# Two weight transfers issued from ScalarE's queue instead of SyncE's

### What is the reference?

```python
xn = _layernorm(x)                                   # (4, 1024, 128)
q = einsum('btc,chd->bhtd', xn, query_mat)           # k, v likewise, 16 heads of 64
w = softmax(where(causal, einsum('bhtd,bhzd->bhtz', q, k) * 64 ** 0.5, -inf))
attn = einsum('btc,cz->btz', einsum('bhtz,bhzd->bhtd', w, v) heads side by side, linear_m1)
aff = softmax(xn @ Wr + br)                          # 31 experts, the best 3 are kept as gates
routed = sum over e of gates[e] * (gelu(xn @ We1[e] + Be1[e]) @ We2[e] + Be2[e])
shared = gelu(xn @ ws1 + bs1) @ ws2 + bs2
result = x + attn + shared + routed + xn
```

### What was edited?

ScalarE's queue issues the two value transfers right after the first key weights, ahead of its wait for `wr_zero` and of the small transfers `br_rows` and `other`. SyncE's queue issues only the late key and query weights after `wr_raw`.

```diff
@@ sync
             load_weights(sp, 1)
             sp.wait_ge(wr_zero, 2)
             sp.dma_start(wr_raw[:, 0:E], wr).then_inc(wr_in, DMA)
-            for n in range(2, len(WEIGHT_PARTS)):
+            for n in range(4, len(WEIGHT_PARTS)):
                 load_weights(sp, n)
@@ scalar
             act.dma_start(x_sb[:, SLOTS:KT, :], x[:, SLOTS:KT, :]).then_inc(x_in[1], DMA)
             load_weights(act, 0)
+            for n in range(2, 4):
+                load_weights(act, n)
             act.wait_ge(wr_zero, 2)
             act.dma_start(br_rows[:, 0:E], br.rearrange("(a e) -> a e", a=1).to_broadcast([P, E])).then_inc(br_in, DMA)
             act.dma_start(other[:, :], other_bias).then_inc(other_in, DMA)
```

### Where does the old version spend its time?

The page is one execution under the profiler, slowest core; times in us unless marked ns, Lnnn a source line. Parts: engine busy times, 40 slices in busy tenths (PEclk is TensorE's granted clock), DMA queues, the critical chain, the costliest instruction groups (busy, mean ns, idle before and its releaser), DMA issues.

```text
span 193.9 us, 4143 instructions; the slowest of 8 cores (188.3 to 193.9 us)
## 1 busy us (share of the span) xinstructions
PE 181.3 (94%) x1481; PEld 141.1 (73%) x1481; DVE 135.6 (70%) x348; ACT 139.1 (72%) x305; POOL 115.4 (60%) x167
## 2 busy tenths in 40 slices
PE   6667999999999999999999999999999999978982
PEld 2447776777668688888787878887898868656771
DVE  2880959998776667886786958866384954775474
ACT  3481189894877988849989668898976987288640
POOL 8449502959998865500790498506880098889820
PEclk9995589999999999999999999999999999999998
DMA  4430599590000043405070233142214211110101
GB/s 138 151 150 0 189 320 241 199 320 34 27 14 30 27 133 111 168 0 166 13 248 14 44 121 108 31 139 98 69 49 135 81 59 41 43 29 15 30 14 54
DMA packets 9172, 18.69 MB, mean 96 GB/s; under 512 B 1728, under 2 KB 3680, under 8 KB 8896
## 3 DMA queue, kind: packets, MB, share of 16 engines
q1 hardware_dynamic: 7136, 14.93, 24.1%
q0 software_dynamic: 1296, 3.02, 5.5%
q10 hardware_dynamic: 720, 0.48, 0.8%
HBM read 11.87 MB, written 6.55 MB: 95 GB/s over the span
## 4 chain that ended last, share of the span: by engine, by line
PE 60%; POOL 24%; issue 5%; DMA 5%; DVE 2%; ACT 1%; SPq 1%; POOLq 0%; DVEq 0%; ACTq 0%
PE scores L683 13%; PE ring L694 12%; POOL probs L531 9%; PE o_ps L721 8%; POOL w_ring L562 6%; PE ring L790 6%; PE ring L803 5%; DMA w_raw<-wk 5%; POOL xs L546 3%; PE ring L777 3%; POOL probs L525 3%; PE ring L662 2%; PE scores L648 1%; PE scores L653 1%; PE scores L649 1%
## 5 line engine op out<-in xcount | busy, mean ns | idle before, releaser
L531 POOL TENSOR_SCALAR probs<-probs,row_inv 128x1024 f32<-128x1024 f32 (+3 forms) x64 | 49.1, 772 | 46.1 <-DVE row_inv L1063 44.3
L920 ACT ACTIVATE probs<-probs,neg_max 128x512 f32<-128x512 f32 (+3 forms) x64 | 52.5, 821 | 13.0 <-DVE neg_max L1058 8.5
L1058 DVE CUSTOM_DVE_ANT_0 probs<-scores,mask 128x256 f32<-128x256 f32 (+3 forms) x64 | 50.6, 820 | 15.3 <-PE scores L683 15.2
L694 PE MATMUL ring<-ident,probs 128*128 128x128 f32 x288 | 38.8, 276 | 1.3 <-POOL probs L531 1.1
L683 PE MATMUL scores<-k_parts,q_parts 64*128 64x512 f32 (+1 forms) x288 | 36.2, 382 | 1.2 <-DVE neg_max L1058 1.0
L694 PEld LDWEIGHTS ring<-ident,probs 128*128 128x128 f32 x288 | 32.1, 141 | 7.1 <-POOL probs L531 2.6
L721 PE MATMUL o_ps<-turned,v_all 128*64 128x256 f32 (+2 forms) x448 | 35.6, 308 | 0.0
L721 PEld LDWEIGHTS o_ps<-turned,v_all 128*64 128x64 f32 x448 | 24.2, 137 | 11.2 <-issue 4.3
L683 PEld LDWEIGHTS scores<-k_parts,q_parts 64*128 64x128 f32 x288 | 24.1, 190 | 9.8 <-DVE neg_max L1058 3.5
L1067 DVE COPY turned<-ring 128x512 f32<-128x512 f32 x37 | 24.9, 686 | 8.0 <-PE ring L694 7.2
L892 ACT ACTIVATE turned<-ring 128x512 f32<-128x512 f32 x35 | 19.7, 594 | 8.8 <-PE ring L694 8.7
(11 more groups left out here) (151 smaller groups left out, 276.4 us busy)
## 6 DMA issues: line engine op xcount, KB each, us to landing
w_ring<-w SPq DMA_DIRECT2D x7, 514.0 KB, 5.2
tokens<-xs SPq DMA_DIRECT2D x10, 256.0 KB, 3.3
xs<-w_ring SPq DMA_DIRECT2D x2, 1024.0 KB, 9.5
ys<-xn SPq DMA_DIRECT2D x7, 256.0 KB, 2.2
ys<-third_result SPq DMA_DIRECT2D x3, 256.0 KB, 2.9
xs<-w_ring SPq DMA_DIRECT2D x1, 640.0 KB, 14.0
w_raw<-wv SPq DMA_DIRECT2D x2, 256.0 KB, 8.5
w_raw<-wm SPq DMA_DIRECT2D x1, 512.0 KB, 4.6
```

Source lines behind the costliest of these rows:

```text
L531: nc.gpsimd.tensor_scalar(at, at, inv, 1.0, ALU.mult, ALU.mult).then_inc(scaled, 1)
L694: last = nc.tensor.transpose(bank(*key)[:, b * P:(b + 1) * P], tile, ident[:, :])
L920: nc.scalar.activation(at, at, ACT.Exp, bias=neg_max[:, pair % 2, i:i + 1], scale=-1.0, accum_out=row_sum[:, pair % 2, i:i + 1]).then_inc( ...
L1058: nc.vector.tensor_tensor_reduce(probs_of(s, h), score_bank(s, h), masks[s % 2][:, T - width:T], -1.0, -2 * NEG, ALU.add, ALU.min, neg_max ...
```

### What were the times without the change?

| what | before |
|---|---|
| median of three runs | 195.93 us |
| the profiled execution | 195.62 us |
| its span, slowest core (core 5) | 193.9 us |
| spans of the eight cores | 188.3 to 193.9 us |
| TensorE busy, core 5 | 181.3 us, 94% |
| late key weights, core 5: issued, landed | 3.11 us, 12.48 us |
| late key weights, core 6: issued, landed | 3.12 us, 10.15 us |
| `other`, 0.5 KB, core 5: issued, landed | 2.18 us, 8.5 us later |
| first router matmul, core 5 | 15.82 us |
| first score matmul, core 5 | 19.32 us |
| last low part of the first queries (VectorE), core 5 | 13.90 us, for 0.68 us |

### Faster or slower?

The kernel now needs 0.96% less time.

The kernel takes 194.1 us after the change (median of four runs, 193.51 to 194.53), against 196.03 us before it in the same rounds (195.93 us without a run of 219.24 us). The ratio is 0.9904 with a 95% interval of 0.9874 to 0.9934: 1.9 us, or 1%, faster. That run, 12% above the others, counts as disturbed and, like all such runs, is left out of ratios and means. The profiled execution took 194.53 us, with a span of 192.8 us on its slowest core, now core 3.

The account below looks back on a forecast made before the run. The first 16 us were taken as bound by the arrival of the late key and query weights. The slowest core's gain gave 195.9 - 2.2 = 193.7 us, 8 times in 10 between 191.0 and 196.2 us.

Parts of the forecast that it names:

- The last part lands 1 to 2 us earlier: Late key and query weights, issued 0.94 us earlier and sharing the DMA engines with the values, land 1 to 2 us earlier.
- The values use the idle stretch because they stand behind the router weights no longer: Values, no longer queued behind the router weights, may use the microsecond from 5 to 6 us, in which 11 GB/s moved.
- Two queues may fill the engines better: One queue later fills the DMA engines to 0.63; values and late weights on two queues may fill them better.
- 2.4 us of span per us of landing, most of it clock: Core 6 has keys 2.3 us before core 5 and is 5.6 us shorter: about 2.4 us per us, mostly clock.
- The slowest core gets 1 to 4 us, taken as 2.2: Cores with the latest keys must gain a microsecond before their clock gains; slowest core gains 1 to 4 us, 2.2 taken.
- The strongest way to the other side: `other` lands late, the masks and the low parts with it: `other`, behind 512 KB of values, lands 5 us later, delaying first scores past 19.3 us: about 197.5 us; slower: chance 0.15.

### Why was the prediction right?

The main cause: the late key and query weights, on which the router on TensorE waits, land earlier, and with them the router starts earlier and TensorE runs at half clock for a shorter time (mean clock of all cores 0.982 over 37 executions before, 0.987 over 4 after). A kernel that kept one queue and only issued these two transfers ahead of the values took 192.95 us, 1.8% less than before; nothing but the order of transfers differed. In the change itself the core that had its late queries last had them at 13.2 instead of 14.2 us, and the last router started at 15.5 instead of 16.4 us.

What makes them land earlier is shown in part. The values' data no longer stands behind a small transfer and moves in a stretch of 2 us in which the DMA engines were busy for 0.29 of the time and now are for 0.76. That is enough for the gain: with the issue of the late weights held to its old time the kernel still took 193.7 us, 1.2% less than before, while the same kernel with the values behind a small transfer again was only 0.4% faster. It is not the only way to it: with the values behind the small transfer but the late weights issued 0.94 us earlier, as in the change, the kernel took 194.26 us, 0.7% less than before, which is not clearly worse than the change. How the 1.9 us divide between the filled stretch and the earlier issue stays open. A kernel with values and late weights on one queue as before, but the small router transfer moved to the other queue (which also takes one issue from ahead of the late keys), took 193.98 us, 0.8% less than before.

- *The last part lands 1 to 2 us earlier.* Right in size, as far as single executions can tell. The late queries landed 1.0 us earlier on the last core and 0.4 us earlier as a mean of the eight in the first pair of traces, and 3.2 and 1.7 us earlier in a second pair, taken with the same transfers and twelve matmuls added. The 0.94 us of earlier issue was a true figure, but not needed: with the late issues held to 3.08 us and all else as in the change, the kernel took 193.7 us.
- *The values use the idle stretch because they stand behind the router weights no longer.* Right. In four kernels the values stood directly behind the first weights and the stretch was full (mean share 0.76 to 0.95); in five it was mostly empty (0.22 to 0.32), and there they, or the late keys in their place, stood behind a transfer of 128 rows of 124 bytes, on either queue.
- *Two queues may fill the engines better.* Worth at most little. With the values on the second queue, but behind a small transfer, and the late weights issued as late as before, the kernel took 194.82 us, 0.4% less than before (ratio 0.9962, 0.9926 to 0.9998), an interval that nearly touches no change. The Trainium skill, "DMA: Bandwidth & Descriptors", section "Issuing engines are not separate DMA queues", says that transfers of all engines run on the same 16 DMA engines and that issuing from several saves only the issue time. The 0.4% agrees with it in the main; with the late issues held, what stood ahead of the values in their queue was worth 0.8%, twice as much as the second queue.
- *2.4 us of span per us of landing, most of it clock.* The size was too large, as it came from two cores alone. Over the 16 cores of the two traces a fit of span against the landing of the late queries gives 1.7 us per us (correlation 0.93), and over the 56 cores of the seven kernels without added matmuls 1.7 again (0.89). That the reasoning still came near 1.9 us is because it took only 2.2 us, which is 0.9 us of landing at its own price and less than the landing that it forecast; so the nearness of the total is in part luck. How much of it is clock is shown for one core: twelve added matmuls bridge the idle stretch, and on core 5, with its weights landing at the same time, the span of the kernel before fell from 193.9 to 190.3 us, which is 3.6 of the 5.6 us between this core and the quickest. For the whole kernel it stays open: the matmuls made the kernel before 2.3 us faster than the 196.32 us of its rounds, and between it and the change with the same matmuls 0.9 to 1.5 us were left (194.05 and 192.55 us), but without the change its slowest cores still lost clock (mean clock down to 0.979), so these are not all landing.
- *The slowest core gets 1 to 4 us, taken as 2.2.* 1.9 us were measured. That the core with the latest weights sets the time was the right thing to reason from: over 37 executions before and 4 after the slowest core gained 1.7 us (194.0 to 192.3), the fastest 0.3 us.
- *The strongest way to the other side: `other` lands late, the masks and the low parts with it.* It came halfway, and its sum did not close: `other` at 16 us and 2.9 us of VectorE's work give 18.9 us, not the 19.3 us after which it put the first scores. What the traces show is that VectorE's work itself grew: on the slowest core it took 3.9 us from the landing of `other` to the last low part, since the two masks, made while GpSimd was rounding and no longer ahead of it, took 1.20 instead of 0.62 us. `other` landed 9.4 to 10.4 us after its issue at 3.15 us, at up to 13.6 us and not at 16. On cores with an early router it became the last wait ahead of the first scores, as the chain of waits of core 2 after the change shows:

```profile
3.16 9.52 DMA other<-other_bias
12.68 0.02 issue
12.70 0.65 DVE key_at L1245
...
15.90 0.61 DVE q_parts L1050
16.51 0.04 issue
16.55 1.51 PE scores L683 x5
```

  The router there had begun at 14.58 us and takes near 2 us at full clock, so this wait cost about nothing; and core 2 is the quickest of all, with 190.1 us. On the slowest core the last low part began at 16.72 us, for 0.68 us, and the scores, behind the router, only at 18.72 us. By these numbers I estimate that a router 1.3 us earlier would run into it.

The largest gain was that of the kernel with one queue and the late keys and queries ahead of the values (192.95 us, ratio 0.9818, 0.9773 to 0.9862, against 0.9904 for the change). Its late queries landed at 11.65 us as a mean and its early stretch is as empty as before. So a filled stretch is one way to land these two transfers earlier, and not the best one here.

### What carries over to other kernels?

Look at what stands ahead of a large transfer in its queue. In this kernel a small transfer of 128 short rows ahead of it went with DMA engines that were mostly idle for a microsecond or two. Moving either of the two to another queue filled that stretch, and moving what is needed first to the front gained more. Such remedies need not add up, so try each alone. When all cores run the same program, compare them: the spread in when their weights land, and in how long their TensorE runs at half clock, gives the price of a microsecond without an experiment, but as a fit over all cores and not as the quotient of the best and the worst. And ask of a gained microsecond whether it also shortens an idle stretch of TensorE, since the clock that follows can cost as much again: on core 5 it was 3.6 us.

### What did the runs show of the hardware?

- *Idle stretches and the clock.* On core 5 before, TensorE stood idle from 13.0 to 15.8 us and was at half clock from about 15 to 25 us; core 6, idle for 0.4 us in that place, stayed at 1.00. On core 1 after the change 0.3 us of idle time left the clock alone, and 2.3 us on core 3 did not. But the length of the stretch does not settle it: with the late issues held, core 0 was idle for 0.35 us and then at half clock from about 16.2 to 19.6 us, and with the small router transfer moved away core 4 was idle for 1.2 us and stayed at 1.00. The Trainium skill, "TensorE: Matmul & The Clock Gate", Part 1, says that the throttled state is the default and activity releases it; here filler matmuls in the idle stretch kept the clock at 1.00 on core 5, which agrees.
- *The landings move between executions.* In the kernel before, core 6 had its late queries 7.6 us after their issue in one execution; with 12 matmuls added, which do not touch the transfers, it was 10.3 us in another. The mean of the eight cores was 13.06 us in both. That does not hold in general: with the change that mean was 12.6 us in one execution and 11.4 us in another, with the same 12 matmuls added. One core's landing says little, and a difference of less than a microsecond between the means of two executions not much either.
- *A transfer of 0.5 KB can be slow.* `other`, 128 rows of 4 bytes, took 6.4 to 9.4 us before and 9.4 to 10.4 us after the change, where 512 KB of values stand ahead of it. That these are the reason is not shown: in a second execution of the same transfers it took 8.3 to 9.0 us, and with no values ahead of it, in the kernel with the small router transfer moved, 8.6 to 9.5 us.
- *Position or size.* In every empty stretch the large transfer stood behind a small one, was then also the fourth on its queue and not the third, and was issued 0.47 us later. Which of these does it was not tried.
